# The first stage of a graph network: the sources' broadcast issued in pieces, and the message product with the weight as the stationary operand

### Which function is being tuned?

```python
h = jnp.maximum(_layernorm(x, axis=-1), 0.0)
xs = h[:, :B]
xv = h[:, B:].reshape(n, B, 3)
hs = xs @ w_in2f_s / math.sqrt(B)
hv = jnp.einsum('nbc,bf->nfc', xv, w_in2f_v) / math.sqrt(B)
s = hs[idx_j]
v = hv[idx_j]
...
agg = jax.ops.segment_sum(edge.reshape(edge.shape[0], -1), idx_i, num_segments=n).reshape(n, F, 16)
```

### What does the change do?

The setup no longer loads `srcq_i`. The first stage issues that broadcast from ACT's queue in five pieces of 16 tiles each, with a semaphore each, and DVE waits for a piece before the first group that reads it. In the product, the weight (128x32) becomes the stationary operand and the transposed activations of four tiles (500 columns) stream; the result has the messages on the partitions, so it is copied to `mT` by DVE, transposed back by PE (one transpose per tile) and copied to `stage` by DVE. PE's order changes with it: two transposes of the next group, the products of this one, two more transposes of the next, and then the transposes back of this one.

```diff
@@ setup
-                      (T.y[:], A.y.rearrange("(p t) c -> p t c", t=TILES)),
-                      (T.srcq_i[:].rearrange("p t q -> p (t q)"), A.src_tiled.unsqueeze(0).to_broadcast([PARTS, E])))
+                      (T.y[:], A.y.rearrange("(p t) c -> p t c", t=TILES)))
@@ l0_node_messages, vector
+            def messages(g):
+                if g % 4 == 0:
+                    dve.wait_ge(srcs_in[g // 4], 16)
...
                 nc.vector.tensor_tensor(T.same_src[:, tiles], T.srcq_i[:, tiles], bcast(T.src_i[:, tiles], PARTS),
                                         ALU.is_equal).then_inc(chip.sem("same_src_made"), 1)
-                dve.wait_ge(stored[b], ROWS_DMA)
-                for j in range(GROUP):
-                    dve.wait_ge(psM_ready, 1)
-                    nc.vector.tensor_copy(stage[:, b, j], psM[j % 2][0:PARTS].rearrange("p a f -> p (a f)")).then_inc(done, 1)
...
+                dve.wait_ge(psM_ready, 1)
+                nc.vector.tensor_copy(mT[:, b], psM[b][:]).then_inc(done, 1)
+                dve.wait_ge(done, 1)
+                dve.sem_inc(mT_ready, 1)
...
                 nc.vector.tensor_reduce(T.dup[:, tiles], T.earlier[:, tiles], AXIS.X, ALU.add).then_inc(done, 1)
+                dve.wait_ge(stored[b], ROWS_DMA)
+                dve.wait_ge(psR_ready, 1)
+                nc.vector.tensor_copy(stage[:, b], psR[b][0:PARTS]).then_inc(done, 1)
+                dve.sem_inc(stage_ready[b], 1)
...
+            for g in range(GROUPS):
+                if g + 1 < GROUPS:
+                    statistics((g + 1) % 4)
+                messages(g)
@@ scalar
+            for n in range(GROUPS // 4):
+                act.dma_start(T.srcq_i[:, tiles].rearrange("p t q -> p (t q)"),
+                              src_tiled[n * SPAN * PARTS:(n + 1) * SPAN * PARTS].unsqueeze(0).to_broadcast([PARTS, SPAN * PARTS]))\
+                    .then_inc(srcs_in[n], 16)
@@ tensor
-                    transpose(0)
-                    for j in range(GROUP):
-                        if j + 1 < GROUP:
-                            transpose(j + 1)
-                        for c in range(4):
-                            last = nc.tensor.matmul(psM[j % 2][0:PARTS, c], hT[:, j % 2, c], W.in2f[:, min(c, 1)],
-                                                    start=True, stop=True)
+            def products(b):
+                pe.wait_ge(hT_ready, GROUP)
+                for c in range(4):
+                    last = nc.tensor.matmul(psM[b][c * F:(c + 1) * F], W.in2f[:, min(c, 1)], hT[:, b, c], start=True, stop=True)
+            def rows(b):
+                pe.wait_ge(mT_ready, 1)
+                for j in range(GROUP):
+                    last = nc.tensor.transpose(psR[b][0:PARTS, j], mT[:, b, j * PARTS:(j + 1) * PARTS], T.ident[:])
+            def step(n, more=True):
+                after = (n + 1) % 4
+                if more:
+                    transpose(after, 0)
+                    transpose(after, 1)
+                products(n % 2)
+                if more:
+                    transpose(after, 2)
+                    transpose(after, 3)
+                rows(n % 2)
```

More of the change, by code:

```diff
@@ L234, in layernorm_scales, with l0_node_messages @@
     nc.gpsimd.tensor_tensor(shift, shift, rstd, ALU.mult).then_inc(normed, 1)
-def l0_node_messages(chip, sb, ps, x, T, W):
+def l0_node_messages(chip, sb, ps, x, src_tiled, T, W):
     nc = chip.nc
@@ L247, in l0_node_messages @@
     h = sb("h", [PARTS, 2, D])
-    hT = sb("hT", [128, 2, KC, PARTS])
+    hT = sb("hT", [128, 2, KC, GROUP * PARTS])
+    mT = sb("mT", [4 * F, 2, GROUP * PARTS])
     stage = sb("stage", [PARTS, 2, GROUP, MSG])
     psT = ps("psT", 2, [128, KC, PARTS])
-    psM = ps("psM", 2, [128, 4, F])
+    psM = ps("psM", 2, [4 * F, GROUP * PARTS])
+    psR = ps("psR_m", 2, [128, GROUP, MSG])
     loaded, x_free = ([chip.sem(f"{name}_{n}") for n in range(4)] for name in ("x_loaded", "x_free"))
@@ L256, in l0_node_messages @@
     hT_ready, hT_free, psM_ready, psM_free = (chip.sem(n) for n in ("hT_ready", "hT_free", "psM_ready", "psM_free"))
+    mT_ready, psR_ready, psR_free = (chip.sem(n) for n in ("mT_ready", "psR_ready", "psR_free"))
+    srcs_in = [chip.sem(f"srcs_in_{n}") for n in range(GROUPS // 4)]
+    SPAN = 4 * GROUP
     done, var_ready = chip.sem("dve_done"), chip.sem("var_ready")
@@ L312, in statistics @@
                 layernorm_stats(chip, dve, lambda j: xin[n][:, j], stats, mv[:, n % 2], var_ready)
-            def messages(g, b):
-                tiles = ds(g * GROUP, GROUP)
+            def messages(g):
+                b = g % 2
+                tiles = slice(g * GROUP, (g + 1) * GROUP)
+                if g % 4 == 0:
+                    dve.wait_ge(srcs_in[g // 4], 16)
+                    dve.sem_inc(srcs_in[g // 4], -16)
                 nc.vector.tensor_tensor(T.same_src[:, tiles], T.srcq_i[:, tiles], bcast(T.src_i[:, tiles], PARTS),
                                         ALU.is_equal).then_inc(chip.sem("same_src_made"), 1)
-                dve.wait_ge(stored[b], ROWS_DMA)
-                dve.sem_inc(stored[b], -ROWS_DMA)
-                for j in range(GROUP):
-                    dve.wait_ge(psM_ready, 1)
-                    dve.sem_inc(psM_ready, -1)
-                    dve.sem_inc(hT_free, 1)
-                    nc.vector.tensor_copy(stage[:, b, j], psM[j % 2][0:PARTS].rearrange("p a f -> p (a f)")).then_inc(done, 1)
[L326 to L329, removed]
+                dve.wait_ge(psM_ready, 1)
+                dve.sem_inc(psM_ready, -1)
+                dve.sem_inc(hT_free, 1)
+                nc.vector.tensor_copy(mT[:, b], psM[b][:]).then_inc(done, 1)
+                dve.wait_ge(done, 1)
+                dve.sem_inc(done, -1)
+                dve.sem_inc(psM_free, 1)
+                dve.sem_inc(mT_ready, 1)
                 dve.wait_ge(chip.sem("dups_marked"), 1)
@@ L332, in messages @@
                 nc.vector.tensor_reduce(T.dup[:, tiles], T.earlier[:, tiles], AXIS.X, ALU.add).then_inc(done, 1)
-                dve.wait_ge(done, 1)
-                dve.sem_inc(done, -1)
-            statistics(0)
[L337 to L344, removed]
+                dve.wait_ge(stored[b], ROWS_DMA)
+                dve.sem_inc(stored[b], -ROWS_DMA)
+                dve.wait_ge(psR_ready, 1)
+                dve.sem_inc(psR_ready, -1)
+                nc.vector.tensor_copy(stage[:, b], psR[b][0:PARTS]).then_inc(done, 1)
+                dve.wait_ge(done, 2)
+                dve.sem_inc(done, -2)
+                dve.sem_inc(psR_free, 1)
+                dve.sem_inc(stage_ready[b], 1)
+            dve.sem_inc(psR_free, 2)
+            statistics(0)
+            for g in range(GROUPS):
+                if g + 1 < GROUPS:
+                    statistics((g + 1) % 4)
+                messages(g)
             dve.wait_ge(hT_free, 2)
@@ L348, in _ @@
             dve.sem_inc(psM_free, -2)
+            dve.wait_ge(psR_free, 2)
+            dve.sem_inc(psR_free, -2)
         @block.scalar
         def _(act):
+            for n in range(GROUPS // 4):
+                tiles = slice(n * SPAN, (n + 1) * SPAN)
+                act.dma_start(T.srcq_i[:, tiles].rearrange("p t q -> p (t q)"),
+                              src_tiled[n * SPAN * PARTS:(n + 1) * SPAN * PARTS].unsqueeze(0).to_broadcast([PARTS, SPAN * PARTS]))\
+                    .then_inc(srcs_in[n], 16)
             with act.Fori(0, GROUPS // 4):
@@ L366, in _ @@
                         act.sem_inc(psT_ready, -1)
-                        act.wait_ge(hT_free, 1)
-                        act.sem_inc(hT_free, -1)
-                        nc.scalar.activation(hT[:, j % 2], psT[j % 2][:], ACT.Copy).then_inc(hT_ready, 1)
+                        if j == 0:
+                            act.wait_ge(hT_free, 1)
+                            act.sem_inc(hT_free, -1)
+                        nc.scalar.activation(hT[:, b, :, j * PARTS:(j + 1) * PARTS], psT[j % 2][:], ACT.Copy).then_inc(hT_ready, 1)
@@ L371, in _ @@
         @block.tensor
         def _(pe):
-            with pe.Fori(0, GROUPS // 4):
-                for n in range(4):
[L375 to L380, removed]
-                        for c in range(4):
-                            last = nc.tensor.transpose(psT[j % 2][:, c], h[:, j % 2, 0:B] if c == 0 else vectors[:, c - 1],
-                                                       T.ident[0:PARTS, 0:PARTS])
-                        last.then_inc(psT_ready, 1)
-                    transpose(0)
-                    for j in range(GROUP):
-                        if j + 1 < GROUP:
-                            transpose(j + 1)
[L390 to L394, removed]
-                            last = nc.tensor.matmul(psM[j % 2][0:PARTS, c], hT[:, j % 2, c], W.in2f[:, min(c, 1)],
-                                                    start=True, stop=True)
-                        last.then_inc(psM_ready, 1)
@@ new lines, in transpose @@
+            def transpose(n, j):
```

(36 more changed lines are left out.)

### Where does the old version spend its time?

One profiled execution on the slowest core, in us unless ns is written; L12 is line 12 of the kernel. 1 busy time (PEld: TensorE's weight loads), 2 busy tenths in 40 slices (PEclk: granted clock), 3 DMA queues, 4 the chain that ended last, 5 costly groups with the idle time before them and its releaser, 6 DMA issues. The chain is left out here.

```text
span 4476.3 us, 61810 instructions
## 1 busy us (share of the span) xinstructions
PE 3104.3 (69%) x13154; PEld 2398.5 (54%) x13154; DVE 2159.5 (48%) x3664; ACT 1554.7 (35%) x2323; POOL 1988.2 (44%) x1601
## 2 busy tenths in 40 slices
PE   4963322647769898885896477989878589647633
PEld 4952212535547676663685344767756468544322
DVE  2432213635532121556564876432155656586766
ACT  2542320017744343332331143434333233114476
POOL 1336645541100044774683052004477468305598
PEclk9995555558779999998898588999999889758755
DMA  5754431037732222774444401222267444440155
GB/s 171 222 150 85 95 93 25 1 75 207 214 92 92 86 92 90 206 215 130 119 131 120 127 5 32 92 86 92 95 195 214 142 117 130 122 128 5 50 165 156
DMA packets 318006, 522.27 MB, mean 117 GB/s; under 512 B 164436, under 2 KB 176089, under 8 KB 300186
## 3 DMA queue, kind: packets, MB, share of 16 engines
q1 hardware_dynamic: 131888, 355.87, 26.1%
q0 software_dynamic: 186048, 165.69, 15.6%
HBM read 273.35 MB, written 262.22 MB: 120 GB/s over the span
## 5 line engine op out<-in xcount | busy, mean ns | idle before, releaser
L1624 PE MATMUL psP<-w_high,x_high 128*125 128x512 f32 x1920 | 777.3, 405 | 203.5 <-PEq L1620 202.8
L1624 PE MATMUL psP<-w_high,x_low 128*125 128x512 f32 x1920 | 765.6, 399 | 0.0
L1624 PE MATMUL psP<-w_low,x_high 128*125 128x512 f32 x1920 | 764.0, 398 | 0.0
L1576 DVE TENSOR_TENSOR x_low<-xT,x_high 128x1000 fp32r<-128x1000 f32 (+1 forms) x320 | 300.6, 940 | 735.9 <-DVEq L1574 735.9
L1534 ACT ACTIVATE row<-psP 125x512 f32<-125x512 f32 x480 | 287.4, 599 | 811.0 <-ACTq L1533 811.0
L1568 POOL TENSOR_TENSOR row<-row,bias_row 125x512 f32<-125x512 f32 x160 | 206.7, 1292 | 782.3 <-POOLq L1567 782.3
L1624 PEld LDWEIGHTS psP<-w_high,x_high 128*125 128x125 f32 x1920 | 360.6, 188 | 345.5 <-issue 260.5
L1624 PEld LDWEIGHTS psP<-w_high,x_low 128*125 128x125 f32 x1920 | 360.3, 188 | 93.0
L1624 PEld LDWEIGHTS psP<-w_low,x_high 128*125 128x125 f32 x1920 | 361.3, 188 | 85.4
L1524 ACT ACTIVATE x_high<-xT 128x1000 fp32r (+3 forms) x320 | 266.0, 833 | 161.6 <-ACTq L1519 136.4
L1816 POOL DMA_INDIRECT v_rows<-v,src_i x160 | 211.1, 1319 | 173.2 <-issue 158.9
(11 more groups left out here) (283 smaller groups left out, 6090.5 us busy)
## 6 DMA issues: line engine op xcount, KB each, us to landing
k<-row SPq DMA_DIRECT2D x160, 224.0 KB
q<-row SPq DMA_DIRECT2D x160, 224.0 KB
v<-row SPq DMA_DIRECT2D x160, 224.0 KB
attn_rows<-agg SPq DMA_DIRECT2D x40, 896.0 KB
agg_l<-xT SPq DMA_DIRECT2D x40, 448.0 KB
agg<-xT SPq DMA_DIRECT2D x20, 896.0 KB
xin_d<-in_x SPq DMA_DIRECT2D x40, 448.0 KB
x_rows<-xin_d SPq DMA_DIRECT2D x20, 896.0 KB
```

Source lines behind the costliest of these rows:

```text
L1576: nc.vector.tensor_tensor(x_low[:, b], xs, x_high[:, b], ALU.subtract).then_inc(s["split_ready"], 1)
L1624: last = nc.tensor.matmul(psP[k % 4][0:PARTS], x[:, b, c, j * PARTS:(j + 1) * PARTS], w[:, c], start=n == 0, stop=n == len(parts) - 1)
```

### What were the times without the change?

| | before |
|---|---|
| median of 3 runs | 4470.61 us (4463.63 to 4475.21) |
| the profiled execution's own time | 4478.08 us |
| its span in the profile | 4476.3 us |
| busy in the span: PE, DVE, ACT, POOL | 69%, 48%, 35%, 44% |
| PE busy between 100 and 250 us | 145.6 of 150 us |
| DMA between 100 and 250 us | 207 to 225 GB/s |

### What was predicted before the run?

PE bounds the first stage before; after the change a ring of waits does, at 18.5 us a turn against 10.5. 19 turns cost 152 us, less 32 at the start: 120 us more, 4590 us, 8 in 10 between 4540 and 4635.

### What happened to the run time?

The edit cost 1.2% of the run time.

The kernel with the change takes 4530.56 us (median of four runs, 4514.59 to 4544.29) against 4471.75 us before: a ratio of 1.0123 with a 95% interval of 1.0082 to 1.0164, 59 us slower. Measured a second time beside other kernels it took 4525.81 us against 4469.74 us, 1.0116 (1.0093 to 1.0139).

A forecast was written before the change was run, and what follows sets the result against it.

The forecast's parts named there:

- PE bounds the stage before: First stage of the kernel before: PE busy 48.41 of 50 us, a group's 48 instructions taking 10.5 us.
- A ring of waits will set the pace: First stage after the change: engines wait on each other, one group per turn, 16.7 to 20.4 us, taken as 18.5.
- Statistics to relu: First stage, start of a turn: from a group's statistics to its relu, 5.96 us, read from rows.
- relu to the first transposes' end: First stage, within a turn: from relu to the end of the first two tiles' transposes, 2.85 us.
- the second pair: First stage, within a turn: PE's transposes of two more tiles after the products, estimated at 1.75 us.
- the rows back: First stage, within a turn: PE's transposes of the product's result back to rows, estimated at 0.9 us.
- copy and hand-over: First stage, end of a turn: DVE copies the rows and hands over, estimated at 1.2 us.
- the 0.3 us of semaphore: First stage, within a turn: semaphore delay between the first two tiles' transposes and the products, estimated at 0.3 us.
- Products 3.7 to 7.4 us: First stage, within a turn: a group's eight 500-column product instructions on PE, estimated at 3.7 to 7.4 us.
- The start credits 32 us: Setup: the wait for the 5 MB broadcast, 37 us at 136 GB/s, goes; 32 us are credited as saved.
- the pieces would hide: First stage: at the slower pace DMA has more room, so the broadcast pieces cost nothing visible.
- 19 turns at 8 us more: First stage: 19 turns of 18.5 us instead of 10.5 us cost 152 us more.

### Why was the prediction half right?

Forecast: 4590 us, between 4540 and 4635, slower with 0.91. Measured: 4530.56 us. The direction and the mechanism held; the size, 120 us, was twice the measured 59, mainly because one term of the turn was too large.

- *PE bounds the stage before, with 10.5 us a group.* That held: before, PE was busy for 48.4 of 50 us and the statistics followed each other every 10.3 to 10.5 us.
- *A ring of waits will set the pace.* That held, and it is the main cause of the slowdown. With the change DVE may not take the statistics of group g+2 before it has copied the rows of group g, PE makes these rows only after the last transposes of group g+1, and the transposes of group g+2 need the statistics. One turn of 14.0 us serves one group. PE was busy for only 17 of 50 us, and every engine waited for another. With the statistics taken two groups ahead and nothing else in the work altered, a turn took about 9 us and the kernel 4422.3 us, 52 us faster than the kernel before, of which the broadcast in pieces alone gives 8. So the new product is cheaper; the order in which the engines hand it on is what cost.
- *The terms of the turn.* Statistics to relu 5.96 us was 5.87; relu to the first transposes' end 2.85 was 2.86; the second pair 1.75 was 1.48; the rows back 0.9 were 0.68; copy and hand-over 1.2 was 1.28; the 0.3 us of semaphore could not be seen. The first two were read from rows of the kernel before, the others estimated; all transfer well.
- *Products 3.7 to 7.4 us, taken as about 5.5.* This is the step that failed: they took 1.83 us. The forecast put the eight instructions one behind the other, at a pitch taken from a lone product of the same width. But the four blocks write to four different ranges of 32 partitions, and so use four ranges of the array's columns, and these stream at once: four of the eight start within 0.02 us, and the eight took 1.90 us at the lower clock, about as long as one lone product of that width, a pair of instructions, took in the kernel before at that clock (1.87 us, at 343 us). With all four blocks put into one range they took 4.1 to 5.7 us, a turn about 17.3 us and the kernel 4571.2 us, within the range forecast for the change. The Trainium skill states this on the page "TensorEngine Tiling (Array Packing)", under "Key Properties" (different tiles can load and multiply in parallel) and "When to Use Tiling" (a stationary operand of 32 columns gives four-fold column tiling). The trace agrees: four pairs in the time of one. The diff showed it, in the slices of the accumulator.
- *The start credits 32 us.* The statistics started 29.4 us earlier, close. That the pieces would hide held only because the ring was slow: in the kernel before, with the broadcast in pieces alone, two turns grew from 10.3 to 17.6 and 18.5 us, behind stores that landed 22 and 30 us after their issue instead of 2.3, and of 29.7 us only 8 reached the median.
- *19 turns at 8 us more cost 152 us.* They cost 69.2 us (198.8 to 268.0 us from the first statistics to the last). With 29.4 us won at the start the stage ends 38.9 us later. The forecast put its whole 120 us there and nothing behind the stage, where about 20 of the measured 59 us arise; so in the stage itself it was further off than the two totals show. A sum with 1.83 us for the products and the other terms as forecast gives a turn of 14.8 us and about 4520 us.
- *What is not explained.* The medians are 56 to 59 us apart, and 39 of them arise in the first stage. In one profile 27 us more came from the feed-forward stages, where the granted clock stood at 0.66 instead of 1.00 for about 60 us in each layer; a second profile of the same kernel took only 2 us more than before behind its first stage. That second profile and the one of the kernel before are only 41 us apart: the first lies 6.5 us below the median of the change, the other 7 to 8 us above the medians of the kernel before. Whether the remaining 17 to 20 us of the median are the change's own, or belong to that clock or to the spread of executions, is open.

### What carries over to other kernels?

When a change makes one engine's work cheaper and reorders it, follow the waits around once: find which instruction of group g+2 needs which of group g, and add up the durations on that path. With a lead of one group that sum is the pace: here it made 14.0 us a turn out of engines that were each busy for about 6 us of it or less. A lead of two groups does not simply halve it: the pace fell to about 9 us, not 7, since another, shorter ring, between VectorE and GpSimd, then ended last. And before a narrow product is priced, look at where its output lies: products into different ranges of 32 partitions may run side by side.

### What did the runs show of the hardware?

- Eight product instructions with a stationary operand of 32 columns and 500 streaming took 1.90 us in four column ranges at a granted clock of 0.50, with four of them starting within 0.02 us, and 4.1 to 5.7 us in one range although the clock rose to 1.00 there.
- Eight transposes took 1.90 us behind an idle time of 8 us (granted 0.50) and as little as 1.12 us right behind the dense products (at 59.51 us of the change, granted 1.00). In the kernel before, where PE did little but transposes and narrow products, eight took 1.91 us too, although the record granted 1.00 throughout that stage: there the pace and the recorded clock do not agree. The first entry of that record lies at 314.8 us; before it the clock reads 1.00 even from 0 to 56 us, where PE is busy for 0.8 us. In the change the first entry lies at 45.8 us, and there too eight transposes at 34.55 us, behind 27 us of idling, took 1.90 us under a clock that reads 1.00. The Trainium skill, on the page "TensorE: Matmul & The Clock Gate", Part 1, warns that the recorded clock events can be unreliable. The pace fits that, and no run here tells what the clock was.
- A 5 MB broadcast issued in five pieces beside this stage's loads and stores delayed its first two stores: they landed 18 to 30 us after their issue in three kernels with the pieces, and the first one within 2.3 us in two kernels without.
- The same feed-forward code, with PE 18 of 20 us busy either way, ran for 60 us at a granted clock of 0.66 in one execution and at 1.00 in another; in seven profiles its first instance took 171.8 to 188.4 us.
